# Attention in steps of three slots, with six buffers of probabilities and a ring of six banks

**Trace summary.** The page is one execution under the profiler, slowest core; times in us unless marked ns, Lnnn a source line. Parts: engine busy times, 40 slices in busy tenths (PEclk is TensorE's granted clock), DMA queues, the critical chain, the costliest instruction groups (busy, mean ns, idle before and its releaser), DMA issues.

```text
span 1021.2 us, 13652 instructions
## 1 busy us (share of the span) xinstructions
PE 995.6 (97%) x4785; PEld 728.3 (71%) x4785; DVE 711.8 (70%) x1483; ACT 441.1 (43%) x797; POOL 435.6 (43%) x334
## 2 busy tenths in 40 slices
PE   5999999999999999999999999999999999999998
PEld 4788887555555555554777888888888888888887
DVE  5766676677777777770699887788888555566655
ACT  5534332555566555556354455454432222221220
POOL 2335344233332343323257765566684333323341
PEclk8999999999999999999999999999999999999999
DMA  9363674455554654624514455342574542344312
GB/s 368 119 218 101 176 196 162 129 130 120 116 126 95 143 128 108 137 50 127 157 62 166 165 206 206 135 176 109 201 261 190 198 156 102 144 165 165 130 56 82
DMA packets 40483, 152.67 MB, mean 150 GB/s; under 512 B 9040, under 2 KB 9824, under 8 KB 31328
## 3 DMA queue, kind: packets, MB, share of 16 engines
q1 hardware_dynamic: 32672, 96.23, 28.6%
q10 hardware_dynamic: 7744, 55.58, 18.3%
HBM read 96.74 MB, written 50.47 MB: 144 GB/s over the span
## 4 chain that ended last, share of the span: by engine, by line
PE 79%; DVE 9%; DMA 4%; POOL 3%; issue 3%; ACT 2%; SPq 0%; ACTq 0%; DVEq 0%; POOLq 0%
PE bank L939 15%; PE wide L939 11%; PE bank L750 10%; PE bank L958 9%; PE wide L958 9%; PE wide L669 6%; PE wide L727 5%; PE wide L702 4%; PE bank L685 3%; PE bank L727 2%; PE bank L702 2%; DMA o_rec<-rec_scr 2%; DMA qk_scr<-roped_lo 1%; DMA dens<-x_cols 1%; ACT probs L1080 1%
## 5 line engine op out<-in xcount | busy, mean ns | idle before, releaser
L939 PE MATMUL bank<-x_op,w_op 128*128 128x512 f32 x768 | 180.9, 390 | 0.9 <-DVE hidden L1572 0.7
L939 PEld LDWEIGHTS bank<-x_op,w_op 128*128 128x128 f32 x768 | 143.5, 188 | 31.9 <-issue 1.8
L1080 ACT ACTIVATE probs<-wide 128x512 f32<-128x512 f32 x194 | 109.0, 600 | 77.0 <-PE wide L727 73.3
L750 PE MATMUL bank<-probs,v_all 128*33 128x512 f32 (+3 forms) x768 | 138.1, 490 | 1.3 <-POOL probs L1690 1.3
L939 PE MATMUL wide<-x_op,w_op 128*128 128x512 f32 x576 | 135.8, 389 | 0.0
L1776 POOL TENSOR_TENSOR hid_lo<-hidden,hid_hi 128x1024 fp32r<-128x1024 f32 x32 | 79.5, 2486 | 126.0 <-ACT hid_hi L1177 126.0
L939 PEld LDWEIGHTS wide<-x_op,w_op 128*128 128x128 f32 x576 | 108.0, 188 | 22.6 <-issue 0.2
L1690 POOL TENSOR_SCALAR_AFFINE_SELECT probs<-probs 128x512 f32<-128x512 f32 (+1 forms) x80 | 44.2, 553 | 178.0 <-ACT probs L1080 178.0
L1369 DVE CUSTOM_DVE_ANT_0 wide<-wide,mask 128x512 f32<-128x512 f32 (+3 forms) x177 | 85.8, 493 | 43.1 <-PE wide L702 42.9
L750 PEld LDWEIGHTS bank<-probs,v_all 128*33 128x33 f32 x768 | 38.2, 110 | 61.7 <-issue 34.1
L727 PE MATMUL wide<-qk 98*128 98x512 f32 (+3 forms) x242 | 77.3, 375 | 1.5 <-ACT probs L1080 0.9
(11 more groups left out here) (186 smaller groups left out, 1901.8 us busy)
## 6 DMA issues: line engine op xcount, KB each, us to landing
w_scr<-w_op ACTq DMA_DIRECT2D x16, 1792.0 KB, 6.4
w_op<-w_scr SPq DMA_DIRECT2D x16, 1792.0 KB, 7.2
qk<-qk_scr ACTq DMA_DIRECT2D x42, 512.0 KB, 7.5
qk_scr<-roped_hi SPq DMA_DIRECT2D x32, 256.0 KB
qk_scr<-roped_lo SPq DMA_DIRECT2D x32, 256.0 KB
dn_st<-wffn_dram SPq DMA_DIRECT2D x16, 512.0 KB, 3.7
gu_st<-wffn_dram SPq DMA_DIRECT2D x7, 1024.0 KB, 5.1
x_t<-x_dram SPq DMA_DIRECT2D x16, 256.0 KB, 8.6
```

The costliest lines, as they stand in the source:

```text
L750: inst = nc.tensor.matmul(bank[half][64 * u:64 * u + DH + 1, q:q + width], v_all[:, v0:v0 + DH + 1], probs[slot % NPB][:, u * TC + c:u * T ...
L939: inst = nc.tensor.matmul(ps_bank(product_bank(m, k)), w_cols(m, wp, w, 1)[:, f * P:(f + 1) * P], x_op[x][:, (2 * xp + f) * TC:(2 * xp + f ...
L1080: nc.scalar.activation(probs[slot % NPB][:, u * TC:(u + 1) * TC], exp_bank(slot, u), ACT.Exp).then_inc(exp_done, 1)
```

**Timings so far.**

- median of 3 runs: 1028.01 us
- profiled execution, own time: 1022.88 us
- its span: 1021.2 us
- its mean granted clock of TensorE: 0.997
- TensorE busy in it: 995.6 us (97%)
- VectorE busy: 711.8 us (70%)
- ScalarE busy: 441.1 us (43%)
- GpSimd busy: 435.6 us (43%)

**Computes.**

```python
# x (2, 1024, 512), 16 heads of 32, causal; all float32
sa, ca, ga, sb, cb, gb = silu(c) @ wmod, split in six     # ga, gb kept at least 0.25 from zero
h = layernorm(x) * (1 + ca) + sa
q, k, v = h @ wq.T, h @ wk.T, h @ wv.T                    # q and k then take the rotary turn
probs = softmax(causal(q @ k.T / sqrt(32)))
x = x + ga * ((probs @ v) @ wo.T)
h = layernorm(x) * (1 + cb) + sb
return x + gb * ((silu(h @ w_gate.T) * (h @ w_up.T)) @ w_down.T)
```

**Patch.** Steps of three slots instead of two; six buffers of probabilities instead of four; the maxima of a pair are made in nine slots that begin fifteen before the pair, the first pair's also ahead of the first slot; the copy of the first half out of PSUM stands two slots later. The ring of the first pair's maxima, two banks before, has four from its eleventh block on. In the very first projections the first third of the second is put ahead of the second third of the first. The transposed normalised rows of tile 1 are taken behind projection 4 instead of 3. The second batch's weighted values are laid out by feature block first. Places that only rename a buffer or a view (`probs_of`, `o_view` with `b`) are left out.

```diff
@@ -57,8 +57,10 @@
 HALF_DONE = ((3, 2), (8, 5))
 NS = len(EXP_PIECES)
 NSLOT = NPAIR * NS
-NPB = 4
-LAG = 2
+NPB = 6
+STEP = 3
+assert NS % STEP == 0 and NPB == 2 * STEP
+LAG = 3
 NV = 3
 DIAG = {0: slice(0, 1), 1: slice(0, 2), 3: slice(0, 4, 2), 7: slice(0, 1), 8: slice(0, 2)}
 assert all([(c0 // P) for c0 in (sum(n for _, _, n in piece[:m]) for m, (k, q0, n) in enumerate(piece) if q0 == k * P)]
@@ -68,12 +70,14 @@
 
 MAX_FIRST = {9: 5, 10: 5, 11: 6, 12: 6, 13: 2}
 TURN_FIRST, EARLY = 14, 12
-MAX_PLAN = {1: (-3, (3, 3, 3, 4, 4, 4, 3), 4)}
-for _pair in range(2, NPAIR):
-    MAX_PLAN[_pair] = (NS * (_pair - 1) - 4, (3,) * 8, NS * (_pair - 1) + 4)
+FOUR_FROM = sum(n for st, n in MAX_FIRST.items() if st < 11)
+assert FOUR_FROM % 2 == 0
+MAX_PLAN = {}
+for _pair in range(1, NPAIR):
+    MAX_PLAN[_pair] = (NS * _pair - 5 * STEP, (3,) * 6 + (2,) * 3, NS * _pair - 2 * STEP - 1)
 assert sum(MAX_FIRST.values()) == 2 * NMP and all(sum(n) == 2 * NMP for _, n, _ in MAX_PLAN.values())
-EVAC_AT = (6, 11)
-RECIP_AFTER, LOAD_AFTER, DIVIDE_AFTER, HIGH_AFTER, LOW_AFTER = 3, 6, 13, 14, 15
+EVAC_AT = (8, 11)
+RECIP_AFTER, LOAD_AFTER, DIVIDE_AFTER, HIGH_AFTER, LOW_AFTER = 3, 5, 13, 14, 15
 WO_IN, WO_GATE, WO_STEP = (3, GP * NS + 3), 5, 9
 NB = 6
 NXT = 6
@@ -142,27 +146,20 @@
 
 
 def result_order():
-    out = [("exp", 0, 0), ("exp", 0, 1)]
-    out += [("max", *item) for item in max_items(-3)] + [("exp", 1, 0), ("exp", 1, 1)]
-    out += [("max", *item) for slot in (-2, -1) for item in max_items(slot)]
-    for first in range(0, NSLOT, 2):
-        items = max_items(first) + max_items(first + 1)
-        turned = turn_pair(first)
-        held = 0 if turned is None else 2
-        for n in range(2):
-            if first + 2 < NSLOT:
-                out.append(("exp", first + 2, n))
-            if not held:
-                out += [("max", *item) for item in items[n:n + 1]]
-        if turned is not None:
-            out.append(("max", turned, NRING - 1))
-        for n in range(2):
-            if first + 3 < NSLOT:
-                out.append(("exp", first + 3, n))
-            out += [("max", *item) for item in items[2 - held + n:3 - held + n]]
-        out += [("max", *item) for item in items[4 - held:]]
-        if turn_pair(first + 1) is not None:
-            out.append(("max", turn_pair(first + 1), NRING - 1))
+    out = []
+    for slot in range(STEP):
+        out += [("exp", slot, u) for u in range(2)]
+        out += [("max", *item) for item in max_items(slot - 2 * STEP)]
+    out += [("max", *item) for slot in range(-STEP, 0) for item in max_items(slot)]
+    for first in range(0, NSLOT, STEP):
+        items = [item for slot in range(first, first + STEP) for item in max_items(slot)]
+        ahead = [(slot, u) for slot in range(first + STEP, min(first + 2 * STEP, NSLOT)) for u in range(2)]
+        for n, (slot, u) in enumerate(ahead):
+            out.append(("exp", slot, u))
+            out += [("max", *item) for item in items[n:n + 1]]
+        out += [("max", *item) for item in items[len(ahead):]]
+        if turn_pair(first + STEP - 1) is not None:
+            out.append(("max", turn_pair(first + STEP - 1), NRING - 1))
     return out
 
 
@@ -239,7 +236,8 @@
 
         qk = [sb(f"qk{v}", 4 * S, F32R, (112, 64, 80)[v] * KB) for v in range(NV)]
         qk_early = sb("qk_early", 4 * S, F32R, 32 * KB)
-        probs = [sb(f"probs{k}", 2 * TC, F32, (96 + 4 * k) * KB) for k in range(NPB)]
+        probs = [sb(f"probs{k}", 2 * TC, F32, (96 + 4 * k if k < 4 else 44 + 16 * (k - 4)) * KB) for k in range(NPB)]
+        probs_early = sb("probs_early", 2 * TC, F32, 52 * KB)
         wo_st = sb("wo_st", D, F32, 166 * KB)
         x_cols = [sb(f"x_cols{k}", TC, F32, (162 + 2 * k) * KB) for k in range(2)]
         o_cols = [[sb(f"o_cols{v}_{k}", TC, F32, ((170, 168)[v] + (2, 10)[v] * k) * KB) for k in range(2)] for v in range(2)]
@@ -359,7 +357,9 @@
         def ring_bank(pair, k):
 
             if pair == 0:
-                return wide[1][:, (k % 2) * TC:(k % 2 + 1) * TC]
+                if k < FOUR_FROM:
+                    return wide[1][:, (k % 2) * TC:(k % 2 + 1) * TC]
+                return (wide[1][:, 0:TC], wide[1][:, TC:2 * TC], bank[0][:, :], bank[1][:, :])[k % 4]
             return result_bank[PLACE["max", pair, k] % NB]
 
         def exp_bank(slot, u):
@@ -408,7 +408,13 @@
                 dst = stack(pair)[rows * DH:(rows + 1) * DH, :].bitcast(F32).rearrange("p (w n) -> p w n", w=2)
                 eng.dma_start(dst, src).then_inc(qk_in[pair % NV], 16)
 
-        def o_view(tensor, half, g):
+        def probs_of(slot):
+
+            return probs_early if slot % NPB == 4 and slot < 2 * NS else probs[slot % NPB]
+
+        def o_view(tensor, b, half, g):
+            if b:
+                return tensor[:, :].rearrange("p (f i q) -> p f i q", f=NF, q=P)[:, g, half * TPC:(half + 1) * TPC, :]
             return tensor[:, :].rearrange("p (i f q) -> p i f q", f=NF, q=P)[:, half * TPC:(half + 1) * TPC, g, :]
 
 
@@ -653,12 +659,13 @@
                     inst = nc.tensor.transpose(t_bank(i)[:, f * P:(f + 1) * P], xn_of(i)[:, f * P:(f + 1) * P], ident[:, :])
                 inst.then_inc(xn_t, 1)
 
-            def project_qk(k):
+            def project_qk(k, first=0, last=3):
 
                 c, gg, w, odd = rope_tile(k)
-                after(pe, qk_read, k - 1)
-                n = 0
-                for ww, a in ((wqkv_hi, h1_hi), (wqkv_lo, h1_hi), (wqkv_hi, h1_lo)):
+                if first == 0:
+                    after(pe, qk_read, k - 1)
+                n = first * NF
+                for ww, a in ((wqkv_hi, h1_hi), (wqkv_lo, h1_hi), (wqkv_hi, h1_lo))[first:last]:
                     if k == 0 and n == NF:
                         pe.wait_ge(wqkv_lo_done, 1)
                     if k == 0 and n == 2 * NF:
@@ -669,7 +676,8 @@
                         inst = nc.tensor.matmul(qk_bank[k % 2], ww[:, w0:w0 + 2 * P - 1:2], a[c % 2][:, f * TC:(f + 1) * TC],
                                                 start=(n == 0), stop=(n == 3 * NF - 1))
                         n += 1
-                inst.then_inc(qk_mm, 1)
+                if last == 3:
+                    inst.then_inc(qk_mm, 1)
 
             def project_v(i):
 
@@ -695,7 +703,9 @@
                 if pair:
                     result_bank_free(pe, PLACE["max", pair, k])
                 else:
-                    after(pe, ring_read, k - 1)
+                    after(pe, ring_read, k - 1 if k < FOUR_FROM else k - 3)
+                    if k == FOUR_FROM:
+                        pe.wait_ge(h_done, by_act(NT - 1))
                 if k == 0:
                     pe.wait_ge(qk_in[pair % NV], 48 * (pair // NV + 1))
                 q0, c0 = u * S + i * P, (2 + u) * S + k0
@@ -707,7 +717,7 @@
                 if pair:
                     result_bank_free(pe, PLACE["max", pair, NRING - 1])
                 else:
-                    after(pe, ring_read, NRING - 2)
+                    after(pe, ring_read, NRING - 4)
                 pe.wait_ge(m_step, 3 * (pair + 1))
                 c0 = (pair % 2) * 4 * NI
                 nc.tensor.matmul(ring_bank(pair, NRING - 1)[0:4 * NI, 0:P], m_cols[:, c0:c0 + 4 * NI], ident_r[:, :],
@@ -748,7 +758,7 @@
                     for u in range(2):
                         v0 = (b * NI + kt) * VW + r * (2 * DH + 1) + u * DH
                         inst = nc.tensor.matmul(bank[half][64 * u:64 * u + DH + 1, q:q + width], v_all[:, v0:v0 + DH + 1],
-                                                probs[slot % NPB][:, u * TC + c:u * TC + c + width], start=first, stop=last)
+                                                probs_of(slot)[:, u * TC + c:u * TC + c + width], start=first, stop=last)
                     c += width
                 inst.then_inc(pv_done, 1)
 
@@ -787,13 +797,21 @@
                 if st == 1:
                     pe.wait_ge(wqkv_hi_done, 2)
                     pe.wait_ge(wqkv_lo_done, 2)
-                project_qk(2 * st)
+                if st == 0:
+                    project_qk(0, 0, 1)
+                    project_qk(1, 0, 1)
+                    project_qk(0, 1, 3)
+                else:
+                    project_qk(2 * st)
                 for item in third(items, 0):
                     score(*item)
                 if st == 0:
                     turn_table(0, 1)
                     transpose_xn(4)
-                project_qk(2 * st + 1)
+                if st == 0:
+                    project_qk(1, 1, 3)
+                else:
+                    project_qk(2 * st + 1)
                 if st == 0:
                     pe.wait_ge(hv_done, 1)
                     turn_table(1, 1)
@@ -820,46 +838,34 @@
                     pe.wait_ge(gate_col, 5)
                     nc.tensor.transpose(wide[1][0:2 * NF * B, P:2 * P], gate_bf[:, :], ident[:, :]).then_inc(gate_t, 1)
 
+            pe.wait_ge(ring_read, 2 * NMP)
             project_v(NT - 4)
             project_v(NT - 3)
```

(71 more changed lines are left out.)

**Outcome.** The edit cost 2.7% of the run time.

The changed kernel took 1055.53 us (median of 6 runs, 1053.70 to 1058.29), the kernel before 1027.64 us beside it: ratio 1.0266, interval 1.0236 to 1.0296. It is slower by 28 us, where 1021.2 us had been forecast. Its profiled execution took 1057.54 us, with a span of 1055.8 us.

What follows compares the result with a forecast made beforehand. The prediction took TensorE to bound the attention step. It summed 5.3 + 3.0 - 1.5 = 6.8 us saved, from 1028.0 to 1021.2 us, with a range of 1014.5 to 1029 us.

Steps and rivals of the forecast that it cites:

- TensorE bounds the attention step: Attention: TensorE starts follow almost without idle time while VectorE and ScalarE wait, so its streaming and changes of kind count.
- One group of scores and weighing less saves 0.22 us, 24 fewer 5.3 us: Attention: 72 groups of two slots become 48 of three, each dropped group saving its fixed change cost; 5.3 us saved.
- Three small parts: Before and at attention's start: shorter waits for h's low part, xn and the first maxima's banks; together 3 us saved.
- A heavier start and longer bursts take 1.5 us back: Attention: eighteen row maxima instead of about ten precede the first weighing, and three-slot bursts share six banks; 1.5 us lost.
- The higher evacuation slot: Attention: the first half's later copy out of PSUM was claimed to cost nothing on the path; 0 us.
- bursts of exponentials overrun the ring of six banks: Attention rival: ScalarE lags TensorE's scores, 0.4 us in each of 48 groups adds 19 us; slower by over 1%: chance 0.07.

**Why the prediction was wrong.**

The main cause of the 28 us: the change moved small transfers right behind the 1.5 MB load of the next queries and keys, and engines that run in program order waited for them. The write of the softmax reciprocals, with which GpSimd divides the attention's output, took a median of 6.1 us instead of 1.7 us; the sync engine stood 85.6 us for it instead of 3.8 us, GpSimd 40.8 us for columns of `wo` where it had shown no such wait, and ScalarE 45.5 us instead of 8.5 us for divided outputs that it takes between exponentials. TensorE's six banks of scores then filled with scores that nobody read. It is ScalarE's wait that TensorE felt: in the fastest run below it was 11.4 us, while the sync engine still stood 63.1 us. Three runs show the cause. With the reciprocals made and read back earlier the kernel took 1037.6 us; with two thirds of each load left out and nothing reordered, 1031.1 us; with early reciprocals and the fetch of `wo` moved clear of both the load and the divisions, 1022.5 us, 0.48% under the kernel before (0.9952, 0.9937 to 0.9968). How the 28 us divide between the reciprocals and `wo` is not shown, as no run moved `wo` alone.

The Trainium skill's page DMA: Bandwidth & Descriptors, in Issuing engines are not separate DMA queues, says that transfers begun by different engines run on the same 16 DMA engines and interleave. By that, an 8 KB write from the sync engine's queue is not apart from a load on ScalarE's; the trace agrees, with 7.43 us for the write issued 0.85 us behind the load's start. The same page, in Queues, rings and completion order, has a transfer's semaphore land only after every earlier write from that DMA engine, across its queues; that fits a write of 8 KB that is held until the load is nearly through (the pieces of such a load took a median of 7.3 us to land), and with the load cut to a third the write took 4.5 us. No run here parts that rule from plain waiting for a turn.

Point by point:

- *TensorE bounds the attention step, so what counts is what it streams and what each change between scores and weighing costs.* Right of the kernel before (236.63 of 240 us busy) and of the mended one, with both transfers moved (234.80 us); not of the changed one (222.95 us, at a clock of 0.94).
- *One group of scores and weighing less saves 0.22 us, 24 fewer 5.3 us.* Right in size. Three slots of weighing took 2.71 us to the next start, as three slots of 0.86 us and 0.12 us for the change give. From one turn of maxima to the same turn eleven pairs on, the kernel before took 405.50 - 197.17 = 208.33 us, the mended one 405.05 - 200.47 = 204.58 us: 0.34 us less for each pair of heads, where one and a half groups less give 0.33 us. This is a net figure: in these stretches TensorE was idle for 2.3 us before and 3.4 us in the mended kernel.
- *Three small parts (first projections reordered, four banks for the first maxima, a later second transpose) save 3 us.* Alone they brought 2.6 us, with an interval that just reaches no change. One of them missed: TensorE's wait for `xn`, of which the later transposes were to take 1 us, was 1.9 us with them and 1.8 us before, in one trace of each.
- *A heavier start and longer bursts take 1.5 us back.* Mis-sized. At the start of the attention TensorE stood 1.27 us ahead of the first weighing, and the two stretches of 5 us behind it ran at a clock of 0.60 and 0.71, which takes 5 x 0.40 + 5 x 0.29 = 3.45 us of full speed: 4.7 us, as an estimate.
- *The higher evacuation slot (the first half's copy out of PSUM two slots later) costs nothing on the path.* This step failed: it stood at 0 in the sum, and the kernel took 28 us more. The reciprocals, their write and the division are counted in slots from that copy, and two slots later put the write right behind the load. The turned maxima, now issued in the same slot ahead of it, add to that by the order of the issues. The prediction did not look at what else the sync engine issues in that slot. No run put the copy or the turn back alone, so their shares stay open; with the reciprocals alone made one slot earlier, ahead of the turned maxima, and read back at once, 18 of the 28 us came back.
- *If it ends slower, it is because bursts of exponentials overrun the ring of six banks, 0.4 us in each of 48 groups, about 1040 us.* It did end slower, but for another reason. With the transfers moved, the same bursts cost TensorE 0.6 us at most in a place, 2.9 us in all, from 205 to 480 us. The forecast also had no term for the clock: of the 34.6 us between the spans, 21 us are, as an estimate, the lower mean clock (24.3 less 3.1 us). The same weighing of three slots took 2.71 us at full clock and up to 4.40 us behind a stand.

**What to carry to other kernels.**

When a schedule counts its small transfers in slots from some event, moving the event moves them all: list what each queue issues next to every bulk load, before and after, and which in-order engine waits for each. A wait that an engine names has to be followed one engine further, until it ends at a transfer or at real work: here TensorE named exponentials, ScalarE the division, GpSimd a transfer. And moving a wait to a later slot is no cure when another one stands there; the fetch has to move away from the load and ahead of its reader.

**What the runs showed of the hardware that was not expected.**

The granted clock fell to the lower of its two levels, 1.2 GHz instead of 2.4 GHz, behind a stand of TensorE as short as 1.3 us. The stand of 1.27 us that ended at 188.16 us in the changed kernel was followed by this (length, busy, clock, DMA share, GB/s):

```profile
185.00:190.00 5.00, 3.73 (x16) 1.00 0.59 129
190.00:195.00 5.00, 4.90 (x14) 0.60 0.87 185
195.00:200.00 5.00, 5.00 (x22) 0.71 0.00 0
200.00:205.00 5.00, 5.00 (x31) 1.00 0.38 95
```

Read in stretches of 1 us, the clock was 1.00 up to 191 us, 0.50 or 0.51 from 191 to 197 us, and 1.00 again from 198 us, though TensorE was busy throughout from 191 us on.

The kernel before, whose stands in the attention were none over 0.91 us, kept a clock of 1.00 throughout that stage. Not every longer stand had the same end: in the mended kernel one of 2.68 us, ahead of 501.20 us, left the clock at 1.00. Over the whole changed kernel, 20 us more of idle time came with an estimated 21 us lost to the clock, so on average the added stands cost about twice their length.
